# Differential attention: the context products of a unit in one piece, and the third score group between the halves of the transposes

## The diff under test

The two halves of a unit's context products, of which the second stood between the transposes of the next unit, become one call in the unit itself, where the first half stood. The third score group of the next unit (qt = 2) takes the place between the second and the third transposed chunk; the fourth stays. The closing call for the last unit's second half goes.

```diff
@@ -2549,18 +2549,17 @@
                         pe.wait_ge(mixed_made, unit + 1)
                         transpose_chunk(unit, u, 0)
                         transpose_chunk(unit, u, 1)
-                        if not (first and u == 0):
-                            context(unit - 1, (u - 1) % TURN, (2, 3))
+                        if not (last and u == TURN - 1):
+                            score_pair(unit + 1, (u + 1) % 2, 2)
                         transpose_chunk(unit, u, 2)
                         transpose_chunk(unit, u, 3)
                         if not (last and u == TURN - 1):
-                            score_pair(unit + 1, (u + 1) % 2, 2)
                             score_pair(unit + 1, (u + 1) % 2, 3)
                         if projecting:
                             if u == 1 or u == 2:
                                 pe.wait_ge(w_split, i * 2 + (u + 2))
                             project_k(unit + 3, u + 3)
-                        context(unit, u, (0, 1))
+                        context(unit, u, range(QT))
                         if projecting or last and u == 1:
                             if projecting:
                                 pe.wait_ge(k_low_made, unit + 4)
@@ -2600,8 +2599,6 @@
                 with pe.Fori(1, PAIRS - 1) as i:
                     turn(i, False, False)
                 turn(PAIRS - 1, False, True)
-                units = PAIRS * TURN
-                context(units - 1, TURN - 1, (2, 3))
```

## The program it belongs to

```python
# B, S, D, H, DH = 2, 512, 256, 16, 64 for the data used here; x: 1024 tokens x 256
q = (x @ Wq).reshape(b, s, h, 2, dh)
k = (x @ Wk).reshape(b, s, h, 2, dh)
v = (x @ Wv).reshape(b, s, h, 2 * dh)
attn1 = softmax(einsum('bhsd,bhtd->bhst', q1, k1) * scale)
attn2 = softmax(einsum('bhsd,bhtd->bhst', q2, k2) * scale)
lam = exp(sum(lambda_q1 * lambda_k1)) - exp(sum(lambda_q2 * lambda_k2)) + LAMBDA_INIT
out = einsum('bhst,bhtd->bhsd', attn1 - lam * attn2, vh)
out = layernorm of each head's 128 features, * gw + gb, * (1 - LAMBDA_INIT)
return out.reshape(b, s, -1) @ Wo
```

## Where the time went without the edit

| | |
|---|---|
| time, median of 3 runs | 1566.17 us (1565.16 to 1570.14) |
| the profiled execution's own time | 1565.89 us |
| its span in the profile | 1564.1 us |
| busy over the whole span: TensorE / VectorE / ScalarE | 1473.0 / 1054.1 / 862.0 us |
| differential attention, its transposes from first to last | 1011.3 to 1431.5 us |
| stretch 1119 to 1330 us: TensorE busy, granted clock | 211.0 of 211.0 us, 1.00 |
| the same stretch: VectorE / ScalarE busy | 173.5 / 144.4 us |
| waits 1011 to 1437 us: TensorE's transposes for the mixed scores of VectorE | 6.1 us in 2 waits (longest 4.6) |
| the same stretch: VectorE's reads of the context for TensorE | 14.7 us in 32 waits |

### One profiled run, no edit

How to read it: one execution, slowest core, us unless ns; L and a number is a source line. 1 busy time by engine, 2 the same in 40 slices (tenths; PEclk the granted TensorE clock), 3 DMA queues, 4 the chain that set the end, 5 groups by cost and what they waited for, 6 DMA issues and landing times. The chain is left out here.

```text
span 1564.1 us, 27187 instructions
## 1 busy us (share of the span) xinstructions
PE 1473.0 (94%) x9535; PEld 1230.6 (79%) x9549; DVE 1054.1 (67%) x2020; ACT 862.0 (55%) x1962; POOL 550.1 (35%) x609
## 2 busy tenths in 40 slices
PE   8789989999999999999889989899999999997987
PEld 7578878888888888888566658688888888886976
DVE  3675556676675554444769873688888888887975
ACT  3433345565565433333467745566666666666744
POOL 0145543373353054545677253111011111101552
PEclk9899999999999899999999979999999999999999
DMA  4321101000001363320455330200000000001000
GB/s 161 114 70 54 54 20 56 1 20 20 0 1 43 115 152 86 103 81 27 93 83 71 41 75 1 69 11 21 15 6 20 20 10 10 20 1 56 1 1 27
DMA packets 70053, 71.56 MB, mean 46 GB/s; under 512 B 26104, under 2 KB 59224, under 8 KB 69968
## 3 DMA queue, kind: packets, MB, share of 16 engines
q1 hardware_dynamic: 64416, 64.73, 15.2%
q0 software_dynamic: 4704, 4.40, 2.2%
q10 hardware_dynamic: 848, 1.31, 0.2%
HBM read 59.77 MB, written 1.21 MB: 39 GB/s over the span
## 5 line engine op out<-in xcount | busy, mean ns | idle before, releaser
L2629 ACT ACTIVATE diff_att_probs<-psum,diff_att_neg_max 128x512 f32<-128x512 f32 x256 | 174.3, 695 | 24.3 <-DVE diff_att_neg_max L2699 24.3
L2699 DVE TENSOR_REDUCE diff_att_neg_max<-psum 128x2 f32<-128x1024 f32 x128 | 153.1, 1218 | 24.1 <-PE psum L2519 24.1
L1514 POOL TENSOR_TENSOR gqa_att_probs<-gqa_att_probs,gqa_att_inv_sum 128x128 f32<-128x128 f32 (+3 forms) x128 | 88.1, 720 | 145.7 <-DVE gqa_att_inv_sum L1674 145.7
L2540 PE MATMUL psum<-x_feat,diff_att_mixed_t 128*128 128x128 f32 x1024 | 126.4, 277 | 0.9 <-ACT diff_att_mixed_t L2635 0.8
L2540 PEld LDWEIGHTS psum<-x_feat,diff_att_mixed_t 128*128 128x128 f32 x1024 | 123.1, 194 | 4.5 <-issue 1.9
L561 POOL TENSOR_TENSOR ahead_w_hi<-ahead_w,ahead_zeros 128x512 fp32r<-128x512 f32 x16 | 16.6, 1039 | 272.4 <-DMA ahead_w<-in_L_attn_Wv 272.3
L1135 POOL TENSOR_TENSOR top_scaled<-top_scaled,top_wb 128x512 f32<-128x512 f32 x48 | 65.1, 1363 | 85.4 <-DVE top_scaled L1111 79.2
L1626 ACT ACTIVATE gqa_att_probs<-psum,gqa_att_neg_max 128x128 f32<-128x128 f32 (+3 forms) x128 | 66.4, 525 | 44.5 <-DVE gqa_att_neg_max L1668 44.5
L2711 DVE SCALAR_TENSOR_TENSOR diff_att_mixed<-diff_att_probs,diff_att_ratio 128x512 f32<-128x512 f32 x128 | 87.7, 748 | 1.1
L1111 DVE TENSOR_TENSOR top_scaled<-top_gate,psum 128x512 f32<-128x512 f32 x48 | 32.9, 687 | 78.0 <-PE psum L101 56.2
L1085 ACT ACTIVATE top_gate<-psum 128x512 f32<-128x512 f32 x48 | 28.5, 597 | 101.6 <-PE psum L101 101.5
(11 more groups left out here) (483 smaller groups left out, 4900.6 us busy)
## 6 DMA issues: line engine op xcount, KB each, us to landing
top_wb<-top_w_dram SPq DMA_DIRECT2D x16, 384.0 KB, 3.9
golden_wb<-golden_w_dram SPq DMA_DIRECT2D x8, 512.0 KB, 4.8
top_wb<-top_w_dram SPq DMA_DIRECT2D x16, 256.0 KB, 4.1
mla_att_k_feat<-mla_att_parts SPq DMA_DIRECT2D x56, 64.0 KB, 4.2
mla_att_q_own<-mla_att_parts POOLq DMA_DIRECT2D x112, 32.0 KB, 3.5
ahead_w_nat<-in_L_ffn_w SPq DMA_DIRECT2D x16, 192.0 KB, 3.0
ahead_w_nat<-in_L_ffn_v SPq DMA_DIRECT2D x16, 192.0 KB, 4.7
top_down_w<-in_L_ffn_w SPq DMA_DIRECT2D x1, 3072.0 KB, 11.5
```

Of the source, the lines that this page charges most:

```text
L1514: last = nc.gpsimd.tensor_tensor(tile, tile, inv_sum[:, s, qt:qt + 1].to_broadcast([P, (qt + 1) * P]), ALU.mult)
L2540: last = nc.tensor.matmul(bank[6][:, qt * P:(qt + 1) * P], mixed_t[:, u % 2, kt, qt * P:(qt + 1) * P], v_tok[:, head, b * QT + kt, :], sta ...
L2629: last = nc.scalar.activation(probs[:, qt, m, :], bank[2 * (qt % 2) + m], ACT.Exp, bias=neg_max[:, qt, m:m + 1], accum_out=row_sum[:, qt, ...
L2699: nc.vector.tensor_reduce(neg_max[:, qt, :], psum[:, 2 * (qt % 2):2 * (qt % 2) + 2, :], AX.X, ALU.max, negate=True).then_inc(maxed, 1)
```

## A guess before measuring

The prediction took TensorE to bound the steady attention, with ScalarE's chain beside it not shortened by the change. Its sum was 1566.2 + 52 - 0.5, about 1618 us, with a range of 1608 to 1625 us.

## Timing with the edit

New time over old: 1.0282, so slower.

| | before | after |
|---|---|---|
| median | 1567.56 us (4 runs, 1565.16 to 1570.14) | 1612.52 us (4 runs, 1610.23 to 1615.68) |
| ratio, 95% interval | | 1.0282 (1.0254 to 1.0310) |
| the profiled execution's own time / its span | 1565.89 / 1564.1 us | 1613.57 / 1611.8 us |
| first transposes of the attention, first transposes of unit 31 | 1011.32, 1425.29 us | 1013.54, 1474.35 us |
| stretch 1119 to 1330 us: TensorE busy, granted clock | 211.0 us, 1.00 | 190.4 us, 1.00 |

The kernel became 2.8% slower. One run of the kernel before, in a later series, took 1815.03 us at a mean granted clock of 0.744, and no comparison uses it.

The account below looks back on a forecast made before the run.

Parts of the forecast that it names:

- the moved score group would wait about 1.25 us: Between transposed chunks 1 and 2: score group 2 can't start before about 1254.95, so TensorE, done at 1253.67, idles some 1.25 us.
- VectorE's shorter wait for the context sums: Attention stage: VectorE no longer waits for the context sums, 14.7 us over the stage, but that wait ends nothing on TensorE.
- each unit grows by about 1.80 us: Eight context products move behind the key projection, where TensorE has no idle time; units 0 to 28 pay, 29 x 1.8 = 52 us.
- The end: Last units: TensorE's 6.1 us of waits for mixed scores absorb unit 29's share; the last unit loses a few tenths: about -0.5 us.

## Afterwards

### Why the prediction was right, and what in it was mis-sized

The main cause of the 2.8%: the change took 16 matmuls (half of a unit's context products, 1.80 us) out of a stretch in which TensorE must wait for ScalarE anyway, the gap between the second and the third transposed chunk, and put them where it doesn't. The stretch didn't get shorter, as ScalarE's chain (the copy q_hi of the query projection, the exponentials of the first score group, two copies of transposed chunks, the exponentials of the second score group) sets it: 4.49 us from the first transpose to the fourth score group after, 4.55 us before. Units 1 to 28 grew by 45.9 us together. TensorE was busy throughout in them before; after, it was busy for 380.8 of 422.1 us, so 41.3 us of the growth is idle time, ahead of the third and the fourth score group and ended by ScalarE's exponentials. The remaining 4.6 us show as busy time, which is modelled. Shortening ScalarE's chain alone (q_hi and the two copies took 64 of 512 columns), with TensorE's list untouched, gave back 0.69 us a unit in the changed kernel (kernel 1593.82 us in place of 1612.52) and 0.11 us a unit in the kernel before.

Point by point:

- The prediction said that the steady stage is bound by TensorE and that the change uncovers ScalarE's chain. Confirmed: TensorE was busy for 211.0 us of the 211 us from 1119 to 1330 before, and for 190.4 us after.
- It said that the moved score group would wait about 1.25 us and the fourth would start no earlier than before. Confirmed: 1.15 us, and the fourth group's first weight load starts 4.49 us after the first transpose against 4.50 us forecast.
- It had the third group and the last two transposed chunks done at about 3.7 us after the first transpose, which leaves some 0.8 us of waiting ahead of the fourth group. That was too short: the group took 0.90 us and the transposes 1.09 us, and TensorE waited 0.32 us there. It cost nothing in the sum, as ScalarE's chain sets the fourth group's start.
- It put no cost on the score group's move. Confirmed: with that move alone, and the context halves left where they were, the steady unit took 13.45 us against 13.44 (kernel 1565.06 us, ratio 0.9957, 0.9927 to 0.9987).
- It spoke of the place of the products only, not of their being one piece. Confirmed: with the products in two pieces, neither of them in the gap, the unit took 15.08 us and the kernel 1612.95 us.
- It said that VectorE's shorter wait for the context sums ends nothing on TensorE. The steady units agree: that wait fell by 13.7 us over the stage, VectorE's wait for scores rose by 21 us, and TensorE's new waits are for ScalarE.
- The mis-sized step is the term "each unit grows by about 1.80 us", 29 times. Measured: 1.81 us in unit 0, but 1.64 us in each of units 1 to 28 (45.9 us in all), together 47.7 us and not 52. The 1.80 us was read from start to start in the gap, between transposes of another kind. Joined to the other half, the added 16 matmuls lengthen the piece from 1.83 to 3.48 us, by 1.65 us; the fourth score group starts 0.06 us earlier and the key projection 0.07 us later behind it. Two late pieces cost as much (15.08 us), so the 1.65 us don't come from joining the halves; why the same 16 matmuls spanned 1.80 us in the gap is not shown.
- The end was mis-sized too: forecast -0.5 us, measured -2.2 us, as +0.18 us in unit 29, -1.02 us in unit 30 and -1.36 us from unit 31's first transpose to the end. There TensorE waits for VectorE's mix, so products taken out of the gap cost little, and the earlier score group helps: moved alone it took 0.42 us off unit 29 and 0.58 us off unit 30. The wait ahead of unit 31 fell from 4.58 to 2.21 us. Behind it the code after the attention started 9.43 us after unit 31's first transpose, in place of 13.48 us: half of unit 30's products had stood there for 3.42 us, at half the clock, and now falls into the idle time ahead. Of these 4.05 us some 2.7 were lost again in the code that follows, where the granted clock was 0.57 from 1483.78 to 1487.78 us and had been 1.00 in the first 4 us of that code before. The forecast had no term for the clock.

Sum of the measured terms: 47.7 - 2.2 = 45.5 us. The rest of the 47.7 us between the two profiled spans is 2.2 us by which the attention's first transposes began later (1013.54 against 1011.32 us), in code that is the same; over the seven profiles this start lies between 1009.82 and 1013.86 us.

The medians differ by 45.0 us, where 51.5 were forecast, so the forecast growth was 6.5 us too large. The measured time lies in the forecast range, 1608 to 1625, but below its middle. Chance brought it nearer: the median of the kernel before came out 1.4 us above the 1566.2 from which the sum started.

### What to carry to other kernels

In a software pipeline of several engines, work that stands between an engine's release of the others and its own next wait is free as long as it fits beside the other engine's chain; moved behind that wait it is paid in full, although no engine does more. Here 16 matmuls cost nothing in the one place and 1.65 us a unit in the other. So before moving a piece, read the chain of the other engine across the gap, and compare the start that it allows with the start that the list reaches: here the chain was over at 1257.24 and the list went on at 1257.30, so there was no room to take filler out. Where the chain had been shortened, with the filler in place, ScalarE was 0.66 us early, and the unit gained only 0.11 us by it. To price the move, take what the pieces cost at their new place, and count the units in which another engine is the limit apart.

### What the runs showed of the hardware that was not expected

TensorE's clock fell in steady units of one kernel and not in those of another that idles hardly less. With the context in one piece and the score group left behind the transposes, TensorE idled once in a unit, 1.64 us; with the score group between (the whole change), twice, 1.15 and 0.32 us. The units were equally long (15.07 us) as long as the clock stayed up. But in the kernel with the single wait it fell in five of units 1 to 28, though not in the others with the same wait, and each of the five took 16.54 us. Its four runs took 1618.56 to 1624.20 us at mean granted clocks of 0.971 to 0.975; the kernel with two late pieces, which has the divided wait, took 1609.93 to 1613.98 us at 0.977 to 0.981 in the same series. That the division of the idle time is the cause is not shown. One of the five units, TensorE; the row of the score matmuls q_lo took 0.40 us at the full clock:

```profile
1077.50 1.14 PE L2526 MATMUL psum<-ident,diff_att_mixed 128*128 128x128 f32 x8 [1.64 <-ACT diff_att_mixed_t L2631]
1078.57 0.60 PE L2519 MATMUL psum<-diff_att_k_hi,diff_att_q_hi 64*128 64x512 f32 x2
1078.97 0.63 PE L2519 MATMUL psum<-diff_att_k_hi,diff_att_q_lo 64*128 64x512 f32 x2
```

The Trainium skill, page "TensorE: Matmul & The Clock Gate", in its Part 1 on the clock gate, states that the clock has two levels, 1.2 and 2.4 GHz, and is set by how busy the engine has been of late. This trace agrees on the levels: pairs of score matmuls started every 0.23 us at a granted clock of 1.00, and every 0.42 us where it was 0.50 (1080.0 to 1081.2 us), for some 3.7 us in all; the mean grant of that unit was 0.90. What decides in which units it falls, no run here shows. It fell in unit 0 too, in four of the seven profiled kernels (the two of the change and five variants), to means of 0.79 to 0.90. Two of the four are the kernels with the shorter ScalarE chain, which differ from the kernel before and the kernel after only from the second turn on, and there it stayed at 1.00: 16.25 us against 13.02, and 16.55 against 14.83. In the four the mean grant of the 7 us ahead of unit 0 was 1.00, in the other three 0.76: around this place the clock fell in every profile, either just ahead of the attention or in its first unit. So a unit's length in a single profile can differ by 1.7 to 3.2 us without any edit to it.

The last unit shows it too. Before, TensorE waited 4.58 us for the mixed scores, and the transposes and products behind it ran at half speed (granted clock 0.50 from 1425.3 to 1430.4 us); after, with the wait cut to 2.21 us, the transposes ran at full speed (1.00 from 1474.3 to 1477.0 us):

```profile
1425.29 1.97 PE L2526 MATMUL psum<-ident,diff_att_mixed 128*128 128x128 f32 x8 [4.58 <-DVE diff_att_mixed L2711]
1427.05 3.62 PE L2540 MATMUL psum<-x_feat,diff_att_mixed_t 128*128 128x128 f32 x16
```

```profile
1474.35 1.09 PE L2526 MATMUL psum<-ident,diff_att_mixed 128*128 128x128 f32 x8 [2.21 <-DVE diff_att_mixed L2708]
1475.69 1.15 PE L2526 MATMUL psum<-ident,diff_att_mixed 128*128 128x128 f32 x8 [0.25 <-ACT diff_att_mixed_t L2632]
```
